# One TensorE loop over two transformer layers, with the convolution between them under a condition

### Which function is being tuned?

```python
x = local_stats_transfer(x, style)     # 13 x 13 Gaussian windows
x = block(x, weights_of_layer_0)
x = conv3x3(relu(conv3x3(x, w1, b1)), w2, b2) + x
x = block(x, weights_of_layer_1)

def block(x, ...):                     # 64 x 64 pixels, 16 channels
    fl = ln(patches(x))                # 64 patches of 1024
    pw = softmax(q(fl) @ k(fl).T * scale)       # Wqk_p, 8 heads
    pf = (pw @ v(fl) + dwconv(v(fl))) @ Wout_p  # Wv_p
    ww = softmax(attention of pooled windows)   # Wqk_w
    wv = ln(windows(x)) @ Wv_w         # 4 windows of 16384 -> 1024
    wf = (nds(ww) @ wv + dwconv(wv)) @ Wout_w   # 1024 -> 16384
    return diag_scaled(ww) * pf + wf + x
```

### Which lines change?

TensorE's Python loop over the layers becomes an engine loop, so the layer number `L` is a register. Waits that stood under `if L == 0` are made in both layers, the matmul that repeats the weights of stage 2 moves ahead of the loop, and the convolution is put under an engine condition on `L`. The wait on `wf_ready` moves into the first group of each turn, and the order of two small matmuls is exchanged. The other engines' programs are not touched.

```diff
--- before.py
+++ after.py
@@ -355,14 +355,15 @@
                            start=True, stop=True)
             m.then_inc(image_turned, 1)
             pe.wait_ge(pads_zeroed, 1)
-
-            for L in range(2):
+            pe.wait_ge(l2_landed, 16)
+            mm(bank[7][:, 0:N_L2], cc("repeat", C), l2[:, :], start=True, stop=True).then_inc(l2_repeated, 1)
+
+            with pe.Fori(0, 2) as L:
 
                 pe.wait_ge(image_ready, L + 1)
                 mm(bank[0][:, :], ones, pixels, start=True, stop=True).then_inc(sums, 1)
                 pe.wait_ge(py_ready, L + 1)
-                if L == 0:
-                    pe.wait_ge(vec_copied, 1)
+                pe.wait_ge(vec_copied, 1)
                 for q in range(4):
                     m = mm(bank[3][32 * q:32 * q + 32, 0:32], cc("pool"), py[:, :, :].rearrange("p y (w q) -> p q y w", q=4)[:, q],
                            start=True, stop=True)
@@ -376,11 +377,6 @@
                 pe.wait_ge(sqp_ready, L + 1)
                 mm(bank[3][:, 128:160], ones, pooled_q[:, :, :].rearrange("p a b -> p (a b)"), start=True, stop=True).then_inc(var_sums, 1)
 
-                if L == 0:
-
-                    pe.wait_ge(l2_landed, 16)
-                    mm(bank[7][:, 0:N_L2], cc("repeat", C), l2[:, :], start=True, stop=True).then_inc(l2_repeated, 1)
-
                 fl = a3(0, TOK)
                 pe.wait_ge(fl_ready, L + 1)
                 for s in range(S_QKP, S_VP):
@@ -417,8 +413,7 @@
                         m = turn(bank[n][:, h2 * P:h2 * P + P], area[src][:, h2 * P:h2 * P + P])
                     m.then_inc(qkv_turned, 1)
                 pe.wait_ge(pln_ready, L + 1)
-                if L == 0:
-                    pe.wait_ge(l2_rep_copied, 1)
+                pe.wait_ge(l2_rep_copied, 1)
                 qk_of_windows(S_QKW, S_QKW + 3)
 
                 pe.wait_ge(qt_copied, L + 1)
@@ -457,8 +452,8 @@
                             m = mm(bank[4][f * 64:f * 64 + 64, :], a3(8, TOK)[:, h, :], w[:, t, f], start=(h == 0), stop=(h == HEADS - 1))
                     m.then_inc(slots_used, 1)
                 pe.wait_ge(nds_ready, L + 1)
-                turn(bank[3][0:32, 288:320], ww[:, 2, :], rows=32)
-                mm(bank[3][:, 320:321], cc("spread", 32), wstat[:, 4:5], start=True, stop=True).then_inc(nds_turned, 1)
+                mm(bank[3][:, 320:321], cc("spread", 32), wstat[:, 4:5], start=True, stop=True)
+                turn(bank[3][0:32, 288:320], ww[:, 2, :], rows=32).then_inc(nds_turned, 1)
 
 
                 mm(bank[0][:, :], zeros[:, :], area[9][:, :], start=True, stop=False)
@@ -489,9 +484,10 @@
                 mm(bank[2][:, P:P + 32], wv_rows[:, :], nds_t[:, :], start=True, stop=True).then_inc(wattn_ready, 1)
 
 
-                pe.wait_ge(wf_ready, L + 1)
-                def group(i, g, onto=None):
+                def group(L, i, g, onto=None):
                     for h in range(GROUP):
+                        if h == 0 and g == 0:
+                            pe.wait_ge(wf_ready, L + 1)
                         if onto is None and h == 0:
                             half_there(L, i + TURNS, g)
                         elif onto is not None and h in LAST_CUTS:
@@ -512,10 +508,10 @@
 
                 with pe.Fori(0, TURNS - L) as i:
                     for g in range(2):
-                        group(i, g)
+                        group(L, i, g)
                         turn_group(i * 2 + (2 * TURNS * L + g + 1), g)
 
-                if L == 0:
+                with pe.If(L < 1):
 
                     def conv(n, src, dst):
                         def rows(dy, dx8):
@@ -534,7 +530,7 @@
                     conv(1, hidden, bank[1]).then_inc(conv2_ready, 1)
 
 
-            group(TURNS - 1, 0)
+            group(1, TURNS - 1, 0)
             turn_group(4 * TURNS - 1, 0)
             pe.wait_ge(group_added, added(1, 2 * TURNS - 1))
             for x8 in range(NX8):
@@ -546,7 +542,7 @@
             for s8 in range(4):
                 for j in range(4):
                     mm(bank[7][32 * j:32 * j + 32, s8 * P:s8 * P + P], residual[:, s8, j, :], ident, start=(s8 == 0), stop=False)
-            group(TURNS - 1, 1, onto=residual)
+            group(1, TURNS - 1, 1, onto=residual)
 
 
         @block.scalar
```

### What does the profiler show before the change?

How to read it: one execution, slowest core, us unless ns; L and a number is a source line. 1 busy time by engine, 2 the same in 40 slices (tenths; PEclk the granted TensorE clock), 3 DMA queues, 4 the chain that set the end, 5 groups by cost and what they waited for, 6 DMA issues and landing times.

```text
span 751.0 us, 6989 instructions
## 1 busy us (share of the span) xinstructions
PE 449.7 (60%) x3076; PEld 144.3 (19%) x3076; DVE 91.4 (12%) x254; ACT 38.0 (5%) x79; POOL 9.3 (1%) x21
## 2 busy tenths in 40 slices
PE   6699944444446455455487987544544565555557
PEld 5334200000002111111122342000000121111113
DVE  4756200000002000000006071000000020000000
ACT  2111100000000000000001020000000000000000
POOL 2100000000000000000001000000000000000000
PEclk9589967777777777777787999677777778778779
DMA  9999999999999999999999999999999999999996
GB/s 390 444 397 442 437 444 422 436 426 447 433 426 429 443 430 429 426 443 436 414 442 440 415 431 442 437 436 429 440 429 436 429 440 427 436 433 433 429 420 253
DMA packets 7496, 320.57 MB, mean 427 GB/s; under 512 B 1001, under 2 KB 1281, under 8 KB 1721
## 3 DMA queue, kind: packets, MB, share of 16 engines
q1 hardware_dynamic: 7397, 320.12, 98.8%
q10 hardware_dynamic: 84, 0.23, 0.1%
HBM read 319.86 MB, written 0.49 MB: 427 GB/s over the span
## 4 chain that ended last, share of the span: by engine, by line
DMA 59%; PE 35%; DVE 4%; ACT 1%; issue 1%; SPq 0%; DVEq 0%; ACTq 0%
DMA ring<-halves 59%; PE bank L501 11%; PE bank L473 10%; PE bank L391 4%; PE bank L400 2%; PE bank L408 1%; PE bank L300 1%; PE bank L457 1%; PE bank L525 1%; DVE conv_p L820 1%; PE bank L371 1%; PE bank L318 0%; DMA cst<-blurs 0%; DVE ring L692 0%; PE bank L362 0%
## 5 line engine op out<-in xcount | busy, mean ns | idle before, releaser
L473 PE MATMUL bank<-ring,stage 128*4 128x512 f32 x1024 | 142.2, 718 | 144.5 <-DMA ring<-halves 144.5
L501 PE MATMUL bank<-ring,wf_t 128*32 128x512 f32 x1024 | 146.9, 738 | 115.8 <-DMA ring<-halves 115.8
L501 PEld LDWEIGHTS bank<-ring,wf_t 128*32 128x32 f32 x1024 | 35.7, 132 | 215.2 <-DMA ring<-halves 118.5
L473 PEld LDWEIGHTS bank<-ring,stage 128*4 128x4 f32 x1024 | 27.1, 97 | 259.3 <-DMA ring<-halves 158.3
L300 PE MATMUL bank<-ident,area 128*128 128x128 f32 (+1 forms) x234 | 32.8, 287 | 14.3 <-ACT area L624 11.8
L905 DVE TENSOR_TENSOR image<-bank,image 128x32 f32 (+1 forms) x30 | 5.1, 194 | 273.8 <-PE bank L300 273.8
L870 DVE COPY wv_t<-bank 128x32 f32<-128x32 f32 x2 | 0.4, 191 | 292.4 <-PE bank L300 292.4
L300 PEld LDWEIGHTS bank<-ident,area 128*128 128x128 f32 (+1 forms) x234 | 28.5, 193 | 33.4 <-ACT area L624 25.4
L624 ACT COPY area<-bank 128x512 f32<-128x512 f32 x15 | 8.8, 585 | 279.5 <-PE bank L501 279.5
L391 PE MATMUL bank<-extra,area 128*64 128x512 f32 x64 | 18.9, 757 | 1.9 <-DVE area L779 1.9
L457 PE MATMUL bank<-extra,area 128*64 128x512 f32 x64 | 15.9, 653 | 1.9 <-DVE area L844 1.9
(11 more groups left out here) (197 smaller groups left out, 200.6 us busy)
## 6 DMA issues: line engine op xcount, KB each, us to landing
ring<-halves SPq DMA_DIRECT2D x5, 4096.0 KB, 22.4
extra<-ends SPq DMA_DIRECT2D x4, 4096.0 KB, 17.3
ring<-halves SPq DMA_DIRECT2D x1, 2048.0 KB, 26.1
ring<-halves SPq DMA_DIRECT2D x2, 1024.0 KB, 28.7
ring<-halves SPq DMA_DIRECT2D x33, 29.5
ring<-images SPq DMA_DIRECT2D x1, 512.0 KB, 3.6
area<-window_gains SPq DMA_DIRECT2D x1, 256.0 KB, 13.2
windows_last<-area SPq DMA_DIRECT2D x1, 256.0 KB, 2.0
```

The lines of the kernel that those rows point to most:

```text
L473: m = mm(bank[0][32 * j:32 * j + 4, :], stage[:, k // 8, at:at + 4], w[:, j], start=False, stop=False)
L501: m = mm(bank[6 + g][32 * j:32 * j + 32, :], wf_t[:, h, :], w[:, j], start=(h == 0 and onto is None), stop=(h == GROUP - 1))
```

### How fast was the old version?

| | |
|---|---|
| time, median of 3 runs | 751.72 us (751.68 to 752.82) |
| the profiled execution's own time | 752.75 us |
| its span | 751.0 us |
| TensorE matmul busy | 449.7 us (60%) |
| VectorE busy | 91.4 us (12%) |
| ScalarE busy | 38.0 us (5%) |
| TensorE's waits for weights in the two turn loops | 144.5 + 115.8 us |
| read from HBM | 319.86 MB |

### Did it help?

New time over old: 0.9986, so close to no change.

The changed kernel takes 751.01 us (median of 20 runs, 750.39 to 752.24); the kernel before, run beside it, takes 752.16 us (median of 20 runs, 751.68 to 752.90). The ratio is 0.9986, 95% interval 0.9980 to 0.9992: 1.15 us less. The profiled execution spans 749.3 us, that of before 751.0 us; the first comes from a run at the median (751.01 us), the second from one of the longer runs (752.75 us), so the traces lie 1.7 us apart and the medians 1.15 us.

What follows compares the result with a forecast made beforehand. The prediction took the stream of weights as the bound. With the jump and arithmetic hidden, its terms summed to zero plus a few tenths for chance late issues, giving 751.9 us, 8 times in 10 between 750.9 and 753.9.

Steps and rivals of the forecast that it cites:

- the arithmetic before the waits: Register arithmetic ahead of TensorE's waits: put at 1 to 3 us together with the jump back between layers, hidden.
- the sum: Whole kernel: a change of zero, plus a few tenths of a us for chance late issues.
- The stream sets the time: Whole span: the stream of weights is the bound, its data queue keeping 16 engines occupied for 98.8%.
- No byte is removed: Whole kernel: the change can gain almost nothing, since it takes away no byte and no matmul.
- that queue's 0.20 MB: Queues that carry instructions, whole span: they move only 0.20 MB, set beside a data queue occupied for 98.8%.
- The jump: Between layer 0's second convolution and layer 1's first matmul: 1 to 3 us together with register arithmetic, hidden.
- The slack of 4.5 us: Layer border: extra buffer freed at 419.28, load queue lasting to about 424, so about 4.5 us of delay stays hidden.

### Why was the prediction wrong?

The prediction said that the load stream sets the time, that the change can gain almost nothing because no byte and no matmul is removed, that the jump back and the arithmetic before the waits cost 1 to 3 us and hide in a slack of about 4.5 us, and hence 751.9 us, within 0.2% of before. Measured are 751.01 us against 752.16 us: a small gain clear of noise (ratio 0.9986, 0.9980 to 0.9992), inside the range but not forecast. That it lies inside is in part luck: the sum starts from 751.72 us, the median of three runs, and the median of 20 is 752.16. Counted from there the forecast is 752.3 us, and the change did 1.3 us better.

**The stream sets the time: right.** The landings of 16 slots are 38.70 us apart before and after, and TensorE waits for them in every turn.

**"No byte is removed": the step that failed.** Bytes were removed: those of the program. The code of TensorE's second copy was fetched from memory during layer 1, by the same 16 data engines that stream the weights. The prediction had looked at that queue's 0.20 MB and passed it over as a share of the whole. Before, five 16 KB packets between 414 and 634 us each left one engine without weights for 1.0 to 1.1 us; after, there is none between 255 and 728 us. A share averaged over 16 engines hides this, since a load lands with its slowest engine. These fetches, gone in the changed kernel, are the main cause: from its start on the last half that it waits for in layer 0 to its start on the first one in layer 1, TensorE took 98.21 us before the change and takes 97.14 us after it, 1.07 us less, against 1.15 us between the medians. With the second copy written out again and every other edit of the change kept, this was 98.21 us again and the kernel took 752.04 us, ratio 1.000 to before. Going the other way, more code with the same work cost time: the kernel of before with both loops over turns written out too (24 code packets instead of 12) took 756.68 us, though 2.6 us of that are a later first landing. The number of packets alone does not set the loss: in that kernel four packets fall between the last landing of layer 0 and the second awaited one of layer 1, as in the kernel before, and yet this stretch is 1.39 us shorter (116.29 instead of 117.68 us), while two intervals inside the layers grew by 1.48 us each.

The Trainium skill's page "DMA: Bandwidth & Descriptors", section "Queues, rings and completion order", says that an engine takes its queues in turn, a packet at a time. The gaps agree: one engine, one packet, 1.0 to 1.1 us. The Trainium skill's page "Runtime: NRT & Kernel Launch", section "Instruction fetch mechanics", says that programs are refilled in blocks of 16 KiB and that TensorE holds 128 KiB. The trace agrees with the block: 16 KB a packet. The 128 KiB no run here measures; by estimate they are eight such blocks. In the kernel with 24 packets these return to the same engine after eight, but what is behind this round was not tested.

**The jump: hidden, but not for the reason given.** It cost 0.04 us, not 1 to 3, because the loop's code was still loaded: no 16 KB code packet came between 255 and 728 us. Nor does the arithmetic before the waits show: from the first matmul of layer 1 to the release of the extra buffer it took 18.73 us after and 18.79 us before. The Trainium skill's page "Runtime: NRT & Kernel Launch", section "Instruction fetch mechanics", warns that a taken branch beyond a window of two blocks has to wait for a fetch. Here the measurement decides: a jump back over the whole body of a layer, some five blocks by the packets of the second copy, made no packet. With both loops over turns written out inside the layers' loop, a body more than twice as long, TensorE stalled at the jump, 0.81 and 1.96 us.

**The slack of 4.5 us: too large for some engines.** The prediction let the load queue last 48 us from the last landing of layer 0. (Its rate comes to 431 GB/s from the row that it names, not 435, which adds 0.4 us and changes nothing.) That holds for the slowest engine alone. The kernel with that long body released the extra buffer 46.9 us behind this landing instead of 44.0. Its last data engine was busy for 48.8 us from there, but the first ran dry after 43.7, and seven of them idled 3 to 4 us. With the loop over the `Wv_w` slots written out in layer 1 only, which did not slow TensorE there (44.1 us), engines ahead already ran dry for about 0.8 us at this place. The slack of an uneven stream is that of the fastest engine, which can be near nothing, while the landing waits for the slowest.

**What stays open.** Which of the three packets at the border (414, 439, 455 us) made the step in the kernel before was not separated, nor why the stream starts more unevenly in the kernels with more code; in these the start, and not only the count of packets, moved the time.

### What carries over to other kernels?

In a kernel bound by a stream over all data engines, program code is part of the traffic: a written-out copy is fetched while the stream runs, and each block stops one engine, whose lag sets the landings if it is the one behind. An engine loop is worth having if its body stays loaded, here 1.15 us of 752; a body too long for that brings the fetches back and adds a stall at the jump. Read the queue of instructions by engine and by time, not as a share of all engines, and read a slack from the engine that is furthest ahead.

### What did the runs show of the hardware?

- A 16 KB code packet took about 1.05 us and left one of 16 engines without weights for 1.0 to 1.1 us (a few for 0.93 to 0.97). In the kernel of before with both loops over turns written out, which has 24 packets, it was the same engine again after eight packets, wherever the engines could be followed.
- Such a packet moves a landing only when it meets the engine that is behind: in that kernel two intervals of 38.70 us grew by 1.48 us and the others within a layer by less than 0.1 us.
- A short dry spell of the queue evens the engines out: with the loop over the `Wv_w` slots written out in layer 1 only, the mean lead over the slowest fell from 3.19 to 1.96 us where the engines ahead idled for about 0.8 us.
- TensorE's jump back over the loop body cost 0.04 us with the code loaded, and 0.81 and 1.96 us in two stalls with it not loaded (both loops over turns written out inside the layers' loop).
